# A graph network with a top-2 mixture of experts: adjacency as the moving operand, unnormalised rows stored, fewer slot products, another order of the first lists

### What does this kernel compute?

```python
def gnn(xn, adj, W, b):
    degree = jnp.sum(adj, axis=-1)
    d = jnp.where(jnp.isinf(degree ** -0.5), 0.0, degree ** -0.5)
    norm_adj = adj * d[:, :, None] * d[:, None, :]
    return relu(einsum('bnm,bmo->bno', norm_adj, einsum('bnf,of->bno', xn, W) + b))

def ffn(x, Wr, br, ln_g, ln_b, W1, b1, W2, b2):            # x: the layer-normalised tokens
    top_p, top_idx = top_k(softmax(xt @ Wr + br), 2);  weights = top_p / top_p.sum(-1)
    xe = layernorm(xt)[None] * ln_g[:, None] + ln_b[:, None]
    y = einsum('enh,ehd->end', gelu(einsum('end,edh->enh', xe, W1) + b1), W2) + b2
    return (weights[:, :, None] * take_along_axis(y_tok, top_idx)).sum(1)

x = x + gnn(layernorm(x), adj, W, b)
x = x + ffn(layernorm(x), Wr, br, ln_g, ln_b, W1, b1, W2, b2)
```

### What was edited?

The host lays x and adj out by unit, and adj transposed, so that a unit is one contiguous piece of 2 KB for each partition; TensorE's transpose of adj and ScalarE's copy are gone, and the loaded adjacency is the moving operand of the aggregation. The degree becomes a product with a column of ones. The residual sum x1 moves from GpSimd to VectorE; x1 itself is stored in rows of 132 values with the mean, the scale and the two weights, and VectorE normalises each gathered list in the expert stage (`normal_x`). The router works on x1 with a centred weight, and its scale is applied later. GpSimd's pow becomes two of 128x8 in each step, its constants move from step 4 to step 32 (between the pow of unit 28 and that of unit 29), and it takes over bias preparations from ScalarE. The choice of the two best is made in two halves of 64 graphs. The slots lose eight products that have one row, as their value is now a row of the other operand. The first lists are 12 instead of 24, and `tiles_experts` comes ahead of the last sums.

```diff
-    ROW = 2 * D + 2
+    ROW = D + 4
...
-    FIRST = 2 * RING_B
+    FIRST = AHEAD + 3
     DVE_HI = WB - ACT_HI
...
-    x_u = x.rearrange("(u c) n d -> u n c d", c=GPU)
-    adj_u = adj.rearrange("(u c) n m -> u n c m", c=GPU)
+    x_u, adj_u = x, adj
...
-            ge(sp, z_ok, u - RING_A + 1)
-            ge(sp, adjT_ps, u - RING_A + 1)
+            ge(sp, agg_ps, u - RING_A + 1)
             sp.dma_start(adj_in[:, r], pick(adj_u, u)).then_inc(adj_ld[r], 16)
-        if t.active[7]:
-            u, m, r = t.unit(7)
-            ge(sp, xn_ok, u + 1)
-            ge(sp, xn_act_ok, u + 1)
-            sp.dma_start(pick(rows_u, u)[:, :, 0:2 * D], pair_rows[:, r]).then_inc(rows_st[r], 16)
+        if t.active[TURN]:
+            u, m, r = t.unit(TURN)
+            ge(sp, x1_ok, u + 1)
+            sp.dma_start(pick(rows_u, u)[:, :, 0:D], x1[:, r]).then_inc(rows_st[r], 16)
...
+    sp.wait_ge(scale_ok, UNITS)
     sp.wait_ge(wab_ok, 1)
-    sp.dma_start(rows_c[:, :, 2 * D:2 * D + 2], wab[:, :, :]).then_inc(wab_st, 16)
+    sp.dma_start(rows_c[:, :, D:ROW], scales[:, :, 1:5]).then_inc(wab_st, 16)
...
+        pool.affine_select(out=graph_before[:, :, :], in_=graph_before[:, :, :], compare_op=ALU.is_gt,
+                           fill=0.0, base=0, pattern=[[1, B], [0, PAIRS]], channel_multiplier=-1).then_inc(filled, 1)
+        pool.memset(ones_tw[:, :], 1.0).then_inc(filled, 1)
+        pool.wait_ge(filled, 5)
+        pool.memset(graph_before[:, LATE, :], 1.0).then_inc(filled, 1)
+        pool.wait_ge(filled, 6)
+        const(pool.memset(graph_before[LATE:LATE + 1, :, :], 1.0))
+        pool.wait_ge(consts, 1)
+        const(pool.memset(ones_tw[LATE:LATE + 1, :], float(TW)))
...
+    def high_biases():
+        pool.wait_ge(small_ld, 16 * SMALL)
+        pool.wait_ge(lean_ok, LEAN)
+        pool.wait_ge(y1_ok, 2)
+        pool.tensor_scalar(b1_hl[0:E, :], b1_in[0:E, :], WSCALE, None, ALU.mult).then_inc(b1_ok, 1)
+        pool.wait_ge(b1_ok, 1)
+        pool.tensor_scalar(b1_hl[32:32 + E, :], b1_in[32:32 + E, :], WSCALE, None, ALU.mult).then_inc(b1_ok, 1)
+        pool.wait_ge(b1_ok, 2)
+        pool.tensor_scalar(b2_h[32:33], b2_in[32:33], WSCALE, None, ALU.mult).then_inc(b2_ok, 1)
+        pool.wait_ge(b2_ok, 1)
+        pool.tensor_scalar(wts[0:1, :, B2:WPE], b2_in[0:1], WSCALE, None, ALU.mult).then_inc(b2_ok, 1)
+        pool.wait_ge(b2_ok, 2)
+
     def step(t):
-        if isinstance(t.i, int) and t.unit(0)[0] == 4:
+        if t.active[STAT1]:
+            u, m, r = t.unit(STAT1)
+            ge(pool, z1_ok, u + 1)
+            ge(pool, xs_ok, u - 1)
+            pool.tensor_tensor(y1[:, r % 2], z1[:, r % 2], neg_half[:, 0:2 * GPU], ALU.pow).then_inc(y1_ok, 1)
+        if t.active[STAT2]:
+            u, m, r = t.unit(STAT2)
+            ge(pool, z2_ok, u + 1)
+            ge(pool, scale_ok, u - 1)
+            pool.tensor_tensor(y2[:, r % 2], z2[:, r % 2], neg_half[:, 0:2 * GPU], ALU.pow).then_inc(y2_ok, 1)
+        if isinstance(t.i, int) and t.unit(0)[0] == 2:
+            high_biases()
+        if isinstance(t.i, int) and t.unit(0)[0] == UNITS:
             constants()
-        if t.active[4]:
...
-            pool.tensor_tensor(pair_rows[:, r, :, D:2 * D], x_in[:, r], relu[:, r % 2],
-                               ALU.add).then_inc(x1_ok, 1)
...
-            pool.tensor_tensor(y[:, r % 2, cols], z[:, r % 2, cols], neg_half[:, cols],
-                               ALU.pow).then_inc(y_ok, 1)
...
-        if t.active[0]:
...
-            act.activation(adjT[:, r % 3], bank[r % 2][:, :], ACT.Copy).then_inc(adjT_ok, 1)
...
+        if t.active[TURN]:
+            u, m, r = t.unit(TURN)
+            ge(act, x1T_ps, u + 1)
+            ge(act, lg_ps, u - 1)
+            act.activation(x1T[:, r % 2], bank[3][:, :], ACT.Copy).then_inc(x1T_ok, 1)
...
-        if t.active[STAT2 + 1]:
...
-                last = act.activation(pair_rows[:, r, c, 0:D - 1], pair_rows[:, r, c, D:2 * D - 1], ACT.Identity,
-                                      bias=nm2[:, r % 2, c:c + 1],
-                                      scale=y[:, par, 3 * GPU + c:3 * GPU + c + 1])
-            last.then_inc(xn_act_ok, 1)
-        if t.active[7]:
-            u, m, r = t.unit(7)
-            ge(act, xnT_ps, u + 1)
-            ge(act, lg_ps, u - 1)
-            act.activation(xnT[:, r % 2], bank[6][:, :], ACT.Copy).then_inc(xnT_ok, 1)
...
     def step(t):
+        if t.active[TURN]:
+            u, m, r = t.unit(TURN)
+            ge(pe, x1_ok, u + 1)
+            ge(pe, x1T_ok, u)
+            for c in range(GPU):
+                last = pe.transpose(bank[3][:, c * P:(c + 1) * P], x1[:, r, c], ident[:, :])
+            last.then_inc(x1T_ps, 1)
         if t.active[0]:
             u, m, r = t.unit(0)
             ge(pe, adj_ld[r], 16 * m + 16)
...
-                last = pe.transpose(bank[r % 2][:, c * P:(c + 1) * P], adj_in[:, r, c], ident[:, :])
-            last.then_inc(adjT_ps, 1)
...
+                last = pe.matmul(bank[r % 2][:, c:c + 1], adj_in[:, r, c], ones_col[:, :], start=True, stop=True)
+            last.then_inc(deg_ps, 1)
+        if t.active[LOGITS]:
+            u, m, r = t.unit(LOGITS)
+            ge(pe, x1T_ok, u + 1)
+            for c in range(GPU):
+                last = pe.matmul(raw[:, bass.ds(GPU * u + c, 1), :].rearrange("p c e -> p (c e)"),
+                                 x1T[:, r % 2, c * P:(c + 1) * P], wr_sb[:, :], start=True, stop=True)
+            last.then_inc(lg_ps, 1)
...
             for c in range(GPU):
-                last = pe.matmul(bank[2][:, c * P:(c + 1) * P], xd[:, r % 2, c],
-                                 adjT[:, r % 3, c * P:(c + 1) * P], start=True, stop=True)
+                last = pe.matmul(bank[2][:, c * P:(c + 1) * P], xd[:, r % 2, c], adj_in[:, r, c],
+                                 start=True, stop=True)
             last.then_inc(agg_ps, 1)
...
-    for n in range(2):
+    inside_graph(0)
+    pe.wait_ge(count_ok, 1)
+    pe.matmul(bank[3][:, SCOLS + PAIRS:SCOLS + 2 * PAIRS], ones_h[:, :], counts[:, :], start=True,
+              stop=True).then_inc(total_ps, 1)
+    for n in range(1, 7):
         inside_graph(n)
-    pe.wait_ge(count_ok, 1)
-    pe.matmul(bank[7][:, SCOLS + PAIRS:SCOLS + 2 * PAIRS], ones_h[:, :], counts[:, :], start=True,
-              stop=True).then_inc(total_ps, 1)
-    for n in range(2, 7):
-        inside_graph(n)
-    pe.wait_ge(before_ok, 1)
-    for n in range(7):
-        to_slots(n, ones_h[:, :], from_before[:, graphs(n), :])
-    pe.wait_ge(base_ok, 1)
     for n in range(8):
+        if n % 4 == 0:
+            pe.wait_ge(before_ok, n // 4 + 1)
         if n == 7:
             inside_graph(n)
-            to_slots(n, ones_h[:, :], from_before[:, graphs(n), :])
-        to_slots(n, tile_row_h[:, :], list_base[:, :].unsqueeze(1).to_broadcast([1, B // 8, PAIRS]),
-                 stop=True).then_inc(slot_ps, 1)
+        to_slots(SLOT_BANK[n], ones_tw[:, :], from_before[:, graphs(n), :], stop=True).then_inc(slot_ps, 1)
...
     def turn(u):
-        pe.wait_ge(row_ld[u % RING_B], 16 * (u // RING_B + 1))
+        pe.wait_ge(xn_ok, u + 1)
         ge(pe, xl_ok, u - 1)
-        pe.transpose(bank[4 + u % 2][:, 0:P], tile_row[:, u % RING_B, 0:D], ident[:, :]).then_inc(xT_ps, 1)
+        pe.transpose(bank[4 + u % 2][:, 0:P], xn[:, u % XN], ident[:, :]).then_inc(xT_ps, 1)
...
+        if isinstance(t.i, int) and t.unit(0)[0] >= UNITS + 1:
+            first_half(t.unit(0)[0] - UNITS - 1)
...
-            dve.tensor_reduce(deg[:, r % 2], adj_in[:, r], AX.X, ALU.add)
...
+            ge(dve, deg_ps, u + 1)
+            ge(dve, y1_ok, u - 1)
+            ge(dve, stats1_ok, u + 1)
+            dve.tensor_scalar(z1[:, r % 2, GPU:2 * GPU], bank[r % 2][:, 0:GPU], TINY, None, ALU.max)
+            dve.tensor_copy(deg[:, r % 2], bank[r % 2][:, 0:GPU]).then_inc(deg_ok, 1)
...
+            dve.tensor_tensor(x1[:, r], x_in[:, r], relu[:, r % 2], ALU.add).then_inc(x1_ok, 1)
...
+            ge(dve, y2_ok, u + 1)
+            units = scales[:, bass.ds(GPU * u, GPU), :]
+            dve.tensor_copy(units[:, :, 0:2].rearrange("p c n -> p n c"),
+                            y2[:, r % 2].rearrange("p (n c) -> p n c", c=GPU))
+            dve.tensor_copy(units[:, :, 2], mv2[:, r % 2, :, 0]).then_inc(scale_ok, 1)
...
-            for c in range(GPU - ACT_XN):
-                last = dve.tensor_scalar(pair_rows[:, r5, c, 0:D - 1], pair_rows[:, r5, c, D:2 * D - 1],
-                                         mv2[:, r5 % 2, c, 0:1], y[:, par, 3 * GPU + c:3 * GPU + c + 1],
-                                         ALU.subtract, ALU.mult)
-            last.then_inc(xn_ok, 1)
...
+    def top_two(half, part):
+        gs = slice(half * B // 2, (half + 1) * B // 2)
+        lg, big, is_it, iota = logits[:, gs, :], wide[:, gs, :], mask[:, gs, :], iota_e[:, gs, :]
+        per_e = lambda ap: ap[:, gs].unsqueeze(2).to_broadcast([P, B // 2, E])
+        h = {n: t[:, gs] for n, t in sm.items()}
```

(252 more changed lines are left out.)

196 lines of the change are left out of this document (50 added, 146 removed).

### What did one profiled run look like?

The page is one execution under the profiler, slowest core; times in us unless marked ns, Lnnn a source line. Parts: engine busy times, 40 slices in busy tenths (PEclk is TensorE's granted clock), DMA queues, the critical chain, the costliest instruction groups (busy, mean ns, idle before and its releaser), DMA issues.

```text
span 747.0 us, 24863 instructions
## 1 busy us (share of the span) xinstructions
PE 649.2 (87%) x9170; PEld 605.9 (81%) x9170; DVE 532.5 (71%) x1717; ACT 549.2 (74%) x1011; POOL 481.5 (64%) x430
## 2 busy tenths in 40 slices
PE   3457677776967666999999999999999999999996
PEld 3457677776632446999999999999999999999996
DVE  6197879995677985767767676676767767676774
ACT  3688989996840775777777777777777777777773
POOL 7987777886402005767777676777767677676753
PEclk9878999998995557999999999999999999999999
DMA  7055767777702902222222222222222222222310
GB/s 176 1 169 170 205 191 198 221 217 243 237 10 3 6 0 72 69 67 71 69 70 70 69 69 66 68 67 73 67 67 69 67 71 68 70 71 66 64 32 1
DMA packets 82350, 68.37 MB, mean 92 GB/s; under 512 B 23824, under 2 KB 73126, under 8 KB 82246
## 3 DMA queue, kind: packets, MB, share of 16 engines
q1 hardware_dynamic: 69202, 37.89, 21.8%
q0 software_dynamic: 12400, 28.90, 14.4%
q10 hardware_dynamic: 644, 0.12, 0.1%
HBM read 41.57 MB, written 27.07 MB: 92 GB/s over the span
## 4 chain that ended last, share of the span: by engine, by line
PE 71%; ACT 9%; DVE 7%; DMA 5%; issue 4%; POOL 3%; SPq 1%; POOLq 0%; ACTq 0%; DVEq 0%
PE banks L816 57%; DMA adj_in<-in_adj 4%; PE banks L785 3%; ACT xd L561 3%; PE banks L823 2%; ACT relu L574 2%; ACT pair_rows L587 2%; PE banks L745 2%; PE banks L702 1%; PE banks L694 1%; PE banks L685 1%; ACT aggT L581 1%; PE banks L733 1%; ACT adjT L568 1%; PE banks L676 1%
## 5 line engine op out<-in xcount | busy, mean ns | idle before, releaser
L1129 DVE TENSOR_TENSOR hid_l<-banks,hid_h 128x1024 f16<-128x1024 f32 x155 | 189.9, 1225 | 135.0 <-ACT banks L655 135.0
L816 PE MATMUL banks<-xh,wts 128*128 128x128 f16 x2480 | 234.6, 220 | 3.8 <-DVE xl L1109 3.8
L653 ACT ACTIVATE hid_h<-banks 128x1024 f16<-128x1024 f32 x155 | 158.7, 1024 | 105.7 <-PE banks L816 105.7
L816 PE MATMUL banks<-wts,hid_h 128*128 x2480 | 233.0, 219 | 0.0
L816 PE MATMUL banks<-wts,hid_l 128*128 x1240 | 223.7, 219 | 0.0
L500 POOL DMA_INDIRECT out<-result,list_i x155 | 157.4, 1016 | 100.9 <-DVE result L1120 100.6
L816 PE MATMUL banks<-xl,wts 128*128 128x128 f16 x1240 | 217.1, 220 | 0.0
L492 POOL DMA_INDIRECT tile_row<-token_rows,list_i x155 | 159.8, 1031 | 87.5 <-issue 87.5
L816 PEld LDWEIGHTS banks<-xh,wts 128*128 x2480 | 198.1, 98 | 4.4 <-DVE xl L1109 4.4
L816 PEld LDWEIGHTS banks<-wts,hid_h 128*128 128x128 f16 x2480 | 190.6, 98 | 1.8
L655 ACT ACTIVATE banks<-banks 128x1024 f32<-128x1024 f32 x155 | 156.2, 1008 | 4.9
(11 more groups left out here) (194 smaller groups left out, 966.0 us busy)
## 6 DMA issues: line engine op xcount, KB each, us to landing
token_rows<-pair_rows SPq DMA_DIRECT2D x32, 512.0 KB, 4.0
x_in<-in_x SPq DMA_DIRECT2D x32, 256.0 KB, 3.8
adj_in<-in_adj SPq DMA_DIRECT2D x32, 256.0 KB, 4.2
tile_row<-token_rows,list_i POOLq DMA_INDIRECT x155, 2.9
out<-result,list_i POOLq DMA_INDIRECT x155, 2.3
w_f<-in_w SPq DMA_DIRECT2D x2, 1024.0 KB, 7.7
token_rows<-wab SPq DMA_DIRECT2D x1, 128.0 KB, 22.7
gnn_w_in<-in_gnn_w ACTq DMA_DIRECT2D x1, 64.0 KB, 2.9
```

Of the source, the lines that this page charges most:

```text
L653: act.activation(hid_h[:, u % 3], z, ACT.Gelu, scale=1.0 / WSCALE).then_inc(hh_ok, 1)
L816: last = pe.matmul(out, stationary, moving, start=start, stop=stop)
L1129: dve.tensor_tensor(hid_l[:, u % 3], z_u, hid_h[:, u % 3], ALU.subtract).then_inc(hl_ok, 1)
```

### How long did it take before?

| quantity | value |
|---|---|
| time, median of 3 runs (lowest, highest) | 748.41 us (747.86, 751.2) |
| the profiled execution: its time, its span | 749.08 us, 747.0 us |
| busy share of the span: PE, ACT, DVE, POOL | 87%, 74%, 71%, 64% |
| 100 to 190 us (graph stage): busy PE, DVE, ACT, POOL of 90.0 us | 67.2, 72.8, 81.5, 70.9 us |
| the same stretch: granted TensorE clock, DMA share, rate | 0.94, 0.75, 220 GB/s |
| two successive xd activations of the chain in that stretch | at 123.08 and 127.82 us |
| adj_in loads in the chain of waits up to 300 us | 10.5% of it |
| first routing operation, first expert product in the chain | at 212.13 us, at 285.75 us |
| 300 to 730 us (expert stage): busy PE, DVE, ACT, POOL of 430.0 us | 430.0, 300.3, 327.7, 299.2 us |
| one `tensor_scalar` of 128x127 float32 on DVE; one pow of 128x8, of 128x16 on POOL | 334 ns; 1656 ns, 2916 ns |
| bytes moved | 68.37 MB |

### Did it help?

New time over old: 1.0191, so slower.

| | before | after |
|---|---|---|
| median of 4 runs (lowest, highest) | 748.13 us (741.38, 751.2) | 761.45 us (757.28, 764.53) |
| span of the profiled execution | 747.0 us | 758.5 us |
| first one-hot of pairs / first expert product | 229.60 / 285.75 us | 244.91 / 297.46 us |
| from there to the end of the span | 461.3 us | 461.0 us |
| granted TensorE clock, 60 to 180 us | 0.94 | 0.80 |

The ratio, estimated from all runs, is 1.0191, with a 95% interval of 1.0153 to 1.0229: slower, by 1.5 to 2.3%. By the two chains of waits, the graph stage and the choice of experts end 15.3 us later (244.91 - 229.60), the rest of the routing gives 3.6 us back, and the expert stage is unchanged.

The account below looks back on a forecast made before the run. VectorE was to set the graph step: 20 us early work, 28 steps of 4.1 us, then 18, 9 and 20 us, gaining 45 us by the one-hot of pairs; routing gains 4 and 3 us more. Forecast 696 us, within 680 to 714.

Parts of the forecast that it names:

- VectorE sets the graph step: Graph stage: VectorE, with its own waits, was to bound each of 28 steps at an estimated 4.1 us.
- The start: Graph stage, ahead of the 28 steps: early steps and bias work were to take 20 us.
- the end of the graph stage: After the steps: GpSimd's constants 18 us, VectorE's last three steps 9 us more, choosing the two best 20 us.
- Eight slot products of one row: Routing: eight of 22 slot products of 0.49 us were to fall away, 4 us.
- The earlier first lists: Routing: the first lists were to come 3 us earlier.
- the expert stage: Expert stage: stays at TensorE's pace; 0.33 us more on VectorE per list fits its 0.84 us idle ahead of hid_l.
- the rival: Expert stage: normalisation delays TensorE 0.33 us in all 155 lists, 52 us, ending near 749 us; no separate chance given.
- The late adjacency loads: Graph stage: load stalls, a tenth of the chain up to 300 us, should go as stored rows halve.

### Why was the prediction wrong?

The prediction was 696 us, faster; measured were 761.45 us after 748.13, slower (ratio 1.0191, 1.0153 to 1.0229).

- **Main cause: a ring of waits through TensorE.** The step that failed is that VectorE sets the graph step, at 4.1 us. The prediction added up the work of each engine, found VectorE the longest, and did not follow the waits that close on themselves; a graph step took 5.77 us on average. In the changed kernel TensorE transposes x1 into a single PSUM bank, which ScalarE empties only after relu, and relu waits for a product that TensorE runs behind those transposes. That ring takes 5.12 us at full clock, more than the 4.74 us of an undisturbed step before. With ScalarE's copy put ahead of relu, and nothing else, the kernel took 739.2 us instead of 761.5, and the step 4.80 us.
- **The clock, not thought of at all.** The prediction gives TensorE no price in the graph stage. But the ring runs through four groups of products, and for whole stretches these ran at 1.2 GHz: the mean granted clock from 35 to 195 us was 0.80, against 0.93 before, and a step in such a stretch took 8.0 us, with TensorE full. With the degree product 128 columns wide instead of one, and nothing else, the clock was 0.99 and the kernel took 743.2 us, with a step of 5.03 us on average. The narrow router product alone, put into the kernel before, left clock and time as they were (0.94; 750.6 against 749.2 us); whether the degree's one column is enough by itself, or only next to the router's eight, is open. The order alone also raised the clock, from 0.80 to 0.90; why was not tried.
- **How the two share the loss.** With both edits, copy ahead of relu and wide degree product, the kernel took 735.5 us: 26 us less than the changed kernel, and 13 less than the one before. Each edit alone gave most of that (22 and 18 us), so the prices overlap. With the clock at 0.99 the ring costs 7.8 us (743.2 to 735.5); with the ring open, the one-column product costs 3.8 us (739.2 to 735.5), which is within the spread of those runs; the other 14 us came only where the closed ring and the one-column product stood together.
- **VectorE's step was mis-sized as well.** With both edits VectorE sets the step, as forecast, but at 4.80 us on average and not 4.1: over 28 steps some 20 us of the 39.5 us that still lie above the forecast; the start, the end of the graph stage and the routing, below, are some 13, 2 and 3 us of the rest. In these steps (36 to 165 us) it alone is on the chain and yet busy for only 114.9 of 129.0 us: its operations wait for one another's results, and a busy share doesn't count that.
- **The start.** 20 us were forecast ahead of the regular steps, which begin near 33 us: 13 us more. The degree now stands on TensorE behind products of small weights that land at 11.0 us, so the first pow starts at 14.5 instead of 8.2 us, and the biases on GpSimd take 8.8 us (17.99 to 26.74).
- **Right: the end of the graph stage.** From the constants to the one-hot of pairs 47 us were forecast, 49.2 were measured (195.71 to 244.91). With both edits, the kernel took the same with the constants early and late (736.5 and 735.5 us), so their place is not the cause.
- **Routing: half right.** Eight slot products of one row fell away, as forecast, and from the first slot product to the first list product the time went from 18.0 to 14.7 us: 3.3 us, 4 forecast. The earlier first lists gave 0.3 us instead of 3: VectorE now waits for the first gathered rows (POOL 289.86, landed at 295.3 us) before it goes on with the lists.
- **Right: the expert stage.** It took 461.0 us after 461.3. The 0.34 us of normalisation in each list fitted into VectorE's idle time ahead of hid_l, 0.84 us a list before and 0.58 after; the rival, that TensorE would pay for it with 52 us, did not come true.
- **Loads.** The late adjacency loads went, as forecast: no load is on the chain of the regular graph steps any more, and bytes moved fell from 68.4 to 50.1 MB. The time did not show it, because the ring and the low clock took more than that.

### What carries over to other kernels?

When work leaves one engine of a software pipeline, add up rings as well as engines: start at a buffer with one copy, go from its writer to its reader and through what stands ahead of each in its engine's order, until you are back; if the round is longer than the longest engine, it sets the step. A reorder of one engine's step can open such a ring at no cost. And look at the granted clock in the stage that was changed before explaining its time by anything else.

### What did the hardware show unexpectedly?

TensorE's clock fell while the engine was busy for 2.00 of 2.00 us (112 to 114 us of the changed kernel: 0.78, then 0.50 for 12 us). It had waited 0.99 us for a copy just before, but with the degree product 128 columns wide it waits as long at the same place (0.92 us, ending at 79.80 and at 90.03 us), and the clock stayed at 0.99. The Trainium skill ("TensorE: Matmul & The Clock Gate", "What's actually happening") names 1.2 GHz as the state of an idle TensorE and 2.4 GHz as that of a busy one; the fall in these rows came on an engine that was busy for 8.2 of the 10 us up to 114 us, so here the measurement decides.

A degree product with one column costs almost as much as one with 128: 0.79 and 0.89 us on the chain for four of them. The weight loads are the same for both, 0.19 us each at full clock; that they set the time is likely and was not tried alone. The narrow one had saved 0.1 us a step.
